# Channel-major second queries, unread products on TensorE, ternary magnitudes in twelve pieces, half of the sixth norm on ScalarE, second powers earlier

## What was changed

The second queries are computed channel-major: their bias, divided by the weight's scale, is multiplied by a diagonal matrix of each token's inverse scale and is accumulated in PSUM with the integer product, and the evacuations (one channel half on ScalarE, one on VectorE) leave each token's scale to the exponential. The second half of the queries is computed inside the attention, between its second and third scores. `keep_busy` has TensorE wait for a semaphore and then make products that nothing reads; it stands in most gaps between the stages. The magnitudes of the ternary weights are summed in twelve operations of 512 columns, one for each of twelve attention steps, ahead of the evacuation instead of behind the exponential. The second half of the sixth norm (`layer_norm(5)`) is made on ScalarE, and two table loads of ScalarE are written ahead of their stages. In the third feed-forward the second pair of powers (`rms(1)`) stands ahead of the last two weightings on GpSimd.

```diff
-            sp.wait_ge(w2_abs, 3)
+            load(SQR[:], flat[0:2 * P].partition_broadcast(P), scales_loaded)
+            load(BQR[:], d["bq"].partition_broadcast(P), scales_loaded)
+            sp.wait_ge(w2_abs, W2_PIECES)
...
+            def rstd_offset(n, h, done):
+                half = slice(h * PAIRS, (h + 1) * PAIRS)
+                if h == 0:
+                    pool.wait_ge(ln_ready, B * n)
+                pool.wait_ge(moments_ready, B * n + PAIRS * (h + 1))
+                nc.gpsimd.tensor_scalar(VE[:, half], MV[:, half, 1], LN_EPS, None, ALU.add).then_inc(vareps_ready, 1)
+                nc.gpsimd.tensor_scalar(NMR[:, half], MV[:, half, 0], -1.0, None, ALU.mult).then_inc(vareps_ready, 1)
+                pool.wait_ge(vareps_ready, 2 * n + h + 2 + done)
+                nc.gpsimd.tensor_tensor(RS[:, half], VE[:, half], NEGHALF[:, half], ALU.pow).then_inc(rstd_ready, 1)
+                pool.wait_ge(rstd_ready, 2 * n + h + 1)
+                nc.gpsimd.tensor_tensor(NMR[:, half], NMR[:, half], RS[:, half], ALU.mult).then_inc(ln_offset, 1)
...
-            head_keys(1, K2T)
+            head_keys(1, K2T, range(1))
...
+            head_keys(1, K2T, range(1, 2 * B))
...
-            rstd(5)
+            rstd(5, (0,))
+            rstd_offset(5, 1, 0)
...
                     pool.wait_ge(f2_scaled, 1)
+                    rms(1)
+                    pool.wait_ge(f2_scaled, 2)
                 pool.wait_ge(f2_sq, b + 2)
                 nc.gpsimd.tensor_tensor(H2[:, b, :], H2[:, b, :], LNW[:], ALU.mult).then_inc(f2_weighted, 1)
-            rms(1)
             rstd(6)
-            pool.wait_ge(ln_ready, B * 7)
-            for h in range(2):
-                half = slice(h * PAIRS, (h + 1) * PAIRS)
-                pool.wait_ge(moments_ready, B * 7 + PAIRS * (h + 1))
-                nc.gpsimd.tensor_scalar(VE[:, half], MV[:, half, 1], LN_EPS, None, ALU.add).then_inc(vareps_ready, 1)
-                nc.gpsimd.tensor_scalar(NMR[:, half], MV[:, half, 0], -1.0, None, ALU.mult).then_inc(vareps_ready, 1)
-                pool.wait_ge(vareps_ready, 2 * 7 + 2 * (h + 1))
-                nc.gpsimd.tensor_tensor(RS[:, half], VE[:, half], NEGHALF[:, half], ALU.pow).then_inc(rstd_ready, 1)
-                pool.wait_ge(rstd_ready, 2 * 7 + h + 1)
-                nc.gpsimd.tensor_tensor(NMR[:, half], NMR[:, half], RS[:, half], ALU.mult).then_inc(l7_offset, 1)
+            rstd_offset(7, 0, 1)
+            rstd_offset(7, 1, 2)
...
-            def attention_exp(a, between):
+            def attention_exp(a, scale, between):
...
                         back_out(s - 2)
+                    between(s)
                     if 1 <= s < 2 * B:
...
                                              ps[:, 4:6, :].rearrange("p b n -> p (b n)"), ACT.Copy).then_inc(at_evac, 1)
+                    if s == 0 and a == 1:
+                        query_rows(1)
                     if s < 2 * B:
                         act.wait_ge(at_shift, 16 * a + s + 1)
-                        nc.scalar.activation(EX[:, s % 2], EX[:, s % 2], ACT.Exp, scale=DH ** -0.5).then_inc(at_exp, 1)
-                    between(s)
+                        nc.scalar.activation(EX[:, s % 2], EX[:, s % 2], ACT.Exp, scale=scale(s // 2)).then_inc(at_exp, 1)
...
-                if s in (4, 8, 12):
-                    m = s // 4 - 1
+                i = s - 4
+                if 0 <= i < W2_PIECES:
+                    piece = W2F[:].rearrange("p m n -> p (m n)")[:, i * W2_PIECE:(i + 1) * W2_PIECE]
                     act.wait_ge(w2f_loaded, 16)
-                    nc.scalar.activation(W2F[:, m, :], W2F[:, m, :], ACT.Abs, accum_out=WSUM[:, m:m + 1]).then_inc(w2_abs, 1)
+                    nc.scalar.activation(piece, piece, ACT.Abs, accum_out=WSUM[:, i:i + 1]).then_inc(w2_abs, 1)
             copy_ln(2)
-            attention_exp(0, sum_w2)
+            attention_exp(0, lambda b: DH ** -0.5, sum_w2)
...
-            for b in range(B):
-                if b % PAIRS == 0:
-                    integers(lnT_psum, PAIRS * 4, lnT_done, (FIRST_HALF, SECOND_HALF)[b // PAIRS])
-                act.wait_ge(q_psum, b + 1)
-                nc.scalar.activation(Q2[:, b, :], ps[:, 2 + b % 2, 0:C], ACT.Copy, scale=DEQ[:, b:b + 1]).then_inc(q_scaled, 1)
-            attention_exp(1, lambda s: None)
+            def query_diag(h):
+                act.wait_ge(rounded, PAIRS * h + 1)
+                for b in range(h * PAIRS, (h + 1) * PAIRS):
+                    nc.scalar.activation(DIAG[:, b, :], IDENT[:], ACT.Copy, scale=INV[:, b:b + 1]).then_inc(q_diag, 1)
+            def query_rows(h):
+                act.wait_ge(q_psum, 2 * h + 1)
+                nc.scalar.activation(LT[:, 0, h * NB:(h + 1) * NB], ps[:, 2 + 4 * h, :], ACT.Copy, scale=SW[:, 0:1]).then_inc(qT_ready[0], 1)
+            query_diag(0)
+            integers(lnT_psum, PAIRS * 4, lnT_done, FIRST_HALF)
+            query_rows(0)
+            query_diag(1)
+            integers(lnT_psum, PAIRS * 4, lnT_done, SECOND_HALF, 4)
+            nc.scalar.preload_act_table_set("natural_log_exp_and_others")
+            attention_exp(1, lambda b: GSC[:, b:b + 1], lambda s: None)
...
+            act.wait_ge(ln_offset, 1)
+            act.wait_ge(ln_ready, B * 5 + PAIRS)
+            for b in range(PAIRS, B):
+                nc.scalar.activation(LN[:, b, :], X[:, b, :], ACT.Identity, bias=NMR[:, b:b + 1], scale=RS[:, b:b + 1]).then_inc(ln_ready, 1)
...
+            nc.scalar.preload_act_table_set("silu_and_others")
...
-            def layer_norm(n, floor=None, after_half=None, halves=(0, 1)):
+            def layer_norm(n, floor=None, after_half=None, halves=(0, 1), on_scalar=()):
...
                     half = slice(h * PAIRS, (h + 1) * PAIRS)
-                    dve.wait_ge(rstd_ready, 2 * n + h + 1)
-                    dve.wait_ge(moments_ready, B * n + PAIRS * (h + 1))
-                    for b in range(h * PAIRS, (h + 1) * PAIRS):
+                    if h not in on_scalar:
+                        dve.wait_ge(rstd_ready, 2 * n + h + 1)
+                        dve.wait_ge(moments_ready, B * n + PAIRS * (h + 1))
+                    for b in range(h * PAIRS, (h + 1) * PAIRS) if h not in on_scalar else ():
                         nc.vector.tensor_scalar(LN[:, b, :], X[:, b, :], MV[:, b, 0:1], RS[:, b:b + 1], ALU.subtract, ALU.mult).then_inc(ln_ready, 1)
...
-                        queries_l2(SECOND_HALF)
+                        query_rows(1)
...
+            dve.wait_ge(scales_loaded, 5 * 16)
+            link(nc.vector.reciprocal(SQR[:], SQR[:]))
+            link(nc.vector.tensor_tensor(BQR[:], BQR[:], SQR[:], ALU.mult))
...
-            layer_norm(4, QMAX * 1e-8)
-            def queries_l2(pairs):
-                for j in pairs:
-                    dve.wait_ge(qT_psum, j + 1)
-                    for k in range(KC):
-                        nc.vector.tensor_scalar(LT[:, k, 2 * j * P:(2 * j + 2) * P].rearrange("p (b t) -> p b t", b=2),
-                                                ps[:, 4 + j % 2, :].rearrange("p (b k t) -> p k b t", b=2, k=KC)[:, k],
-                                                SW[:, k:k + 1], BQ2[:, k:k + 1], ALU.mult, ALU.add).then_inc(qT_ready, 1)
-            queries_l2(FIRST_HALF)
+            def score_scales(half):
+                link(nc.vector.tensor_scalar(GSC[:, half], DEQ[:, half], DH ** -0.5, None, ALU.mult))
+            def query_rows(h):
+                dve.wait_ge(q_psum, 2 * h + 2)
+                nc.vector.tensor_scalar(LT[:, 1, h * NB:(h + 1) * NB], ps[:, 3 + 4 * h, :], SW[:, 1:2], None, ALU.mult).then_inc(qT_ready[1], 1)
+            layer_norm(4, QMAX * 1e-8, score_scales)
+            query_rows(0)
...
-            layer_norm(5, 1e-5, scales_l2)
+            layer_norm(5, 1e-5, scales_l2, on_scalar=(1,))
             dve.wait_ge(f2_scales, 2)
...
+            def keep_busy(bank, producer, count, n=2):
+                pe.wait_ge(producer, count)
+                for _ in range(n):
+                    nc.tensor.matmul(ps[:, bank, :], IDENTB[:], CAUSAL[:].rearrange("p a t -> p (a t)"), start=True, stop=True)
...
+            for n in range(2):
+                keep_busy(5, wkv_guess, 2 * n + 2)
+            for n in range(3):
+                keep_busy(5, yT_ready, n + 1)
...
+            keep_busy(2, f0_h, 2 * NH0 - 1)
+            keep_busy(2, f0_hi, 2 * NH0 - 1)
+            keep_busy(2, f0_h, 2 * NH0)
+            keep_busy(2, f0_lo, 2 * NH0 - 1, 1)
...
-            def transpose_q(pairs):
-                for j in pairs:
-                    pe.wait_ge(q_scaled, 2 * j + 2)
-                    if j >= 2:
-                        pe.wait_ge(qT_ready, 2 * (j - 1))
-                    for i in range(2):
-                        for k in range(KC):
-                            last = nc.tensor.transpose(ps[:, 4 + j % 2, (i * KC + k) * P:(i * KC + k + 1) * P],
```

(107 more changed lines are left out.)

## What the kernel has to compute

```python
def _qdq(x):   # per token (or per output channel), 8 bits
    s = jnp.maximum(jnp.max(jnp.abs(x), axis=-1, keepdims=True) / 127.0, 1e-08)
    return jnp.clip(jnp.round(x / s), -127.0, 127.0) * s
def _L2_xattn_ref(x, cond, wq, bq, wkv, bkv, wp, bp):
    q = _qdq(x) @ _qdq(wq).T + bq
    kv = cond @ wkv.T + bkv
    ...
    attn = jax.nn.softmax(jnp.einsum('bnhd,bmhd->bhnm', q, k) * scale, axis=-1)
    o = jnp.einsum('bhnm,bmhd->bnhd', attn, v).reshape(B, N, C)
    out = _qdq(o) @ _qdq(wp).T + bp
def weight_quant(w):   # third feed-forward: ternary weights
    s = 1.0 / jnp.clip(jnp.mean(jnp.abs(wf)), EPS, None)
    return (jnp.clip(jnp.round(wf * s), -1.0, 1.0) / s).astype(w.dtype)
def _L2_ffn_ref(x, w_gate, w_up, w_down, ln_weight):
    h = jax.nn.silu(bit_linear(x, w_gate)) * bit_linear(x, w_up)
    h = rms_norm(h, ln_weight)
    return bit_linear(h, w_down)
x = x + jnp.tanh(g_xattn[0]) * _L0_xattn_ref(8, 128, 256, ..., _layernorm(x, axis=-1), ctx_2048)
x = x + jnp.tanh(g_ffn[0]) * _L0_ffn_ref(_layernorm(x, axis=-1), ...)
x = x + jnp.tanh(g_xattn[1]) * _L1_xattn_ref(_layernorm(x, axis=-1), ctx_2048, ctx_2048)
x = x + jnp.tanh(g_ffn[1]) * _L1_ffn_ref(_layernorm(x, axis=-1), ...)   # 32 experts, 6 per token
x = x + jnp.tanh(g_xattn[2]) * _L2_xattn_ref(_layernorm(x, axis=-1), ctx_2048, ...)
x = x + jnp.tanh(g_ffn[2]) * _L2_ffn_ref(_layernorm(x, axis=-1), ...)
x = x + jnp.tanh(g_xattn[3]) * _L3_xattn_ref(_layernorm(x, axis=-1), ...)
x = x + jnp.tanh(g_ffn[3]) * _L3_ffn_ref(_layernorm(x, axis=-1), ...)
```

## Baseline

| what | before |
|---|---|
| median of 3 runs | 703.01 us (700.69 to 703.2) |
| the profiled execution: time, span | 703.51 us, 701.7 us |
| mean granted TensorE clock | 0.948 |
| TensorE busy | 607.6 us (87%) |
| VectorE busy | 501.8 us (72%) |
| ScalarE busy | 336.3 us (48%) |
| GpSimd busy | 298.7 us (43%) |
| share of TensorE in the chain that ended last | 51%, of which L1979 and L1988 (experts) 38% |

### Profiler output for the unedited kernel

One profiled execution on the slowest core, in us unless ns is written; L12 is line 12 of the kernel. 1 busy time (PEld: TensorE's weight loads), 2 busy tenths in 40 slices (PEclk: granted clock), 3 DMA queues, 4 the chain that ended last, 5 costly groups with the idle time before them and its releaser, 6 DMA issues.

```text
span 701.7 us, 9919 instructions
## 1 busy us (share of the span) xinstructions
PE 607.6 (87%) x3300; PEld 441.3 (63%) x3313; DVE 501.8 (72%) x886; ACT 336.3 (48%) x527; POOL 298.7 (43%) x261
## 2 busy tenths in 40 slices
PE   4988988998799999999999999994798746599785
PEld 3556765554577888888888888872455422477553
DVE  6997767898584666656575756558689698863796
ACT  3863354777533334334333333322476528544684
POOL 4001323233424666655666666552123345710154
PEclk9998999999799999999999999997799979899998
DMA  8810003500206234433333443003000000000001
GB/s 279 314 61 30 1 1 115 213 1 1 92 0 203 106 130 128 148 121 116 127 105 134 125 151 107 30 1 90 1 1 1 1 2 0 1 1 0 1 13 48
DMA packets 26792, 52.62 MB, mean 75 GB/s; under 512 B 3218, under 2 KB 15588, under 8 KB 26372
## 3 DMA queue, kind: packets, MB, share of 16 engines
q1 hardware_dynamic: 26756, 52.17, 21.9%
HBM read 49.40 MB, written 2.76 MB: 74 GB/s over the span
## 4 chain that ended last, share of the span: by engine, by line
PE 51%; DVE 12%; ACT 6%; issue 2%; POOL 2%; DVEq 0%; ACTq 0%; POOLq 0%
PE ps L1979 25%; PE ps L1988 13%; PE ps L1883 2%; PE ps L1745 1%; PE ps L2101 1%; PE ps L2085 1%; DVE EX L1354 1%; DVE MX L1351 1%; ACT EX L938 1%; DVE T L1685 1%; PE ps L2122 1%; PE ps L2108 1%; PE ps L2134 1%; PE ps L2171 1%; POOL X L627 1%
## 5 line engine op out<-in xcount | busy, mean ns | idle before, releaser
L714 POOL TENSOR_TENSOR HE<-HE,CE 128x512 f32<-128x512 f32 x64 | 103.6, 1619 | 103.2 <-DVE HE L1467 96.7
L962 ACT ACTIVATE SGE<-ps 128x512 f32<-128x512 f32 x68 | 40.7, 598 | 158.9 <-PE ps L1979 158.9
L1467 DVE TENSOR_TENSOR HE<-SGE,ps 128x512 f32<-128x512 f32 x68 | 46.4, 682 | 86.3 <-ACT SGE L962 86.2
L1979 PE MATMUL ps<-LH,WH 128*128 128x512 f32 x272 | 84.3, 391 | 0.0
L1979 PE MATMUL ps<-LH,WL 128*128 128x512 f32 x272 | 83.8, 389 | 0.0
L1979 PE MATMUL ps<-LL,WH 128*128 128x512 f32 x272 | 83.8, 389 | 0.0
L1473 DVE TENSOR_TENSOR HLE<-HE,HHE 128x512 fp32r<-128x512 f32 x64 | 51.1, 799 | 15.4 <-ACT HHE L969 15.4
L1979 PEld LDWEIGHTS ps<-LH,WH 128*128 128x128 f32 x272 | 51.3, 189 | 10.7
L1979 PEld LDWEIGHTS ps<-LL,WH 128*128 128x128 f32 x272 | 51.2, 188 | 10.7
L1979 PEld LDWEIGHTS ps<-LH,WL 128*128 128x128 f32 x272 | 51.1, 188 | 10.6
L717 POOL TENSOR_TENSOR WL<-RAWE,WH 128x768 fp32r<-128x768 f32 x30 | 56.9, 1896 | 0.0
(11 more groups left out here) (322 smaller groups left out, 1296.4 us busy)
## 6 DMA issues: line engine op xcount, KB each, us to landing
CE<-comb SPq DMA_DIRECT2D x32, 512.0 KB, 3.9
RAWE<-in_moe SPq DMA_DIRECT2D x34, 384.0 KB, 4.4
W2F<-in_w SPq DMA_DIRECT2D x1, 3072.0 KB, 13.4
W2S<-in_w SPq DMA_DIRECT2D x8, 384.0 KB, 4.4
RAWGU<-in_wgu SPq DMA_DIRECT2D x1, 1408.0 KB, 6.4
X<-in_x SPq DMA_DIRECT2D x2, 512.0 KB, 3.8
CTXT<-in_ctxT SPq DMA_DIRECT2D x1, 1024.0 KB, 5.1
CTX<-in_ctx SPq DMA_DIRECT2D x1, 1024.0 KB, 8.5
```

The costliest lines, as they stand in the source:

```text
L714: nc.gpsimd.tensor_tensor(HE[:, g], HE[:, g], CE[:, slot, g * NB:(g + 1) * NB], ALU.mult).then_inc(ce_done, 1)
L962: nc.scalar.activation(SGE[:, q], ps[:, 2 * q, :], ACT.Silu).then_inc(silu_done, 1)
L1467: nc.vector.tensor_tensor(HE[:, q], SGE[:, q], ps[:, 2 * q + 1, :], ALU.mult).then_inc(up_done, 1)
L1979: last = nc.tensor.matmul(ps[:, 2 * q + m, :], w[:, slot, (2 * m + k) * P:(2 * m + k + 1) * P], x[:, k, g * NB:(g + 1) * NB], start=n == 0 ...
```

## On the chip

The kernel now needs 1.1% less time.

The change took 695.04 us (median of 4 runs, 694.6 to 696.55) against 703.06 us of the kernel before in the same comparison: a ratio of 0.989, 95% interval 0.9865 to 0.9916, 8.0 us faster. The profiled execution's span is 692.7 us, 9.0 us less than before.

A forecast was written before the change was run, and what follows sets the result against it. Outside the expert loop no engine is full, so the chain of short stages sets the end; gains of 3 + 5 + 2 + 3 = 13 us give 690 us, range 684 to 697.

The forecast's parts named there:

- Twelve pieces, 3 us: First attention: 512-column sums of magnitudes nearly fit ScalarE's 0.61 us wait; gain 3 us.
- the estimate of 4 us for three sums: First attention: three sums of magnitudes in ScalarE's chain were estimated to lose about 4 us.
- Queries, 5 us: Second attention: without token-major scaling and transposes, 3 us from an earlier start and 2 us of the slow start.
- its slow first steps: Second attention's start: 8.7 us where two steps at 3.3 take 6.6; 2 us counted as gain.
- this hold: Second attention: the queries' second half still holds ScalarE before the first exponential; 3 us counted for the start.
- Sixth norm and table load, 2 us: Sixth norm: second half off VectorE saves about 1.3 us, the 1.28 us table load leaves the chain; together 2 us.
- Unread products, 3 us net: Gaps between stages: products keep TensorE's clock up in some of about eight, nearly 0.9 us per transpose group; net 3 us.
- a delay by up to two products: Gaps between stages: unread products delay real work by up to two products each, counted within the net 3 us.
- the wait for the last maximum: Before the feed-forward's second transposes: one group of products waits for the last maximum, counted within the net 3 us.
- The earlier powers, nothing: Third feed-forward: the powers moved earlier are hidden behind TensorE and gain nothing.
- The rival, 705 us: Some thirty places: products at half clock cost 0.5 us each, eating all gains; slower by over 0.5% had chance 0.04.

## Looking back

### Why the prediction was right, and which of its steps failed

The forecast was 690 us (684 to 697), 13 us faster, as the sum of four gains: 3 us from summing the magnitudes in twelve pieces, 5 us from the channel-major queries, 2 us from the sixth norm and its table load, 3 us net from the unread products. The change measured 695.04 us against 703.06: faster, in the range, but by 8.0 us. Of the 5 us that are missing, the products are 3, the queries 1.6 and the sixth norm 1; 0.5 us came from a place that the sum didn't have. The range held because it was wide enough for that.

**The main cause is the shorter chains of the two attentions, above all the second queries, and not the clock that the unread products hold up.** With the new queries alone the kernel took 699.27 us against 703.38, a ratio of 0.995 (0.9928 to 0.9973). With the whole change but three big sums instead of twelve pieces it took 697.22 us. With the whole change but none of its unread products it took 695.67 us, as good as the change itself. By the traces: pieces 2.95, queries 3.4, GpSimd's masks out of VectorE's way 0.5 (not run alone), the third feed-forward's table load 1.0 (not run alone): 7.9 us of the measured 8.0, without anything from the products. That the sum comes so close is in part luck: elsewhere the trace without products is 1.2 us shorter than that of the kernel before (ahead of the first attention) and 1.6 us longer (in the third feed-forward), which no edit explains.

**Twelve pieces, 3 us: right.** The stretch from the first to the last exponential of the first attention went from 53.36 to 50.41 us, and back to 53.36 with three sums. The mechanism was as told: ScalarE waits 0.61 us for TensorE at every step, and a piece of 0.62 us and its 0.19 us of readout nearly fit there, while a sum of 1.90 us doesn't. No run left the sums out altogether, so what the pieces still cost is not shown, nor the estimate of 4 us for three sums.

**Queries, 5 us: the mechanism right, one cost left out.** The 5 us were 3 for an earlier start of the second attention and 2 for its slow first steps. With the new queries alone the way from the experts' last evacuation to the first exponential fell from 23.64 to 22.36 us: 1.28 instead of 3. The first scores did start 2.55 us earlier. But the first exponential, which used to start as soon as its input was there, now started 1.30 us later than that, behind ScalarE's evacuation of the second half of the queries. The prediction named this hold and took nothing off for it. The slow steps were worth more than 2 us: the first two took 4.82 and 4.73 us in the kernel before and the next ones 3.15, which is 3.25 us. About 0.9 us of that was TensorE's wait for VectorE's query evacuations (from 501.64, the end of the first exponential, to 502.50). The rest was its clock, which was granted at 0.50 from 502.1 to 508.9 us; eight transposes took 1.94 and 1.81 us there instead of 1.09, and four score products 2.08 instead of 1.13. In none of the seven traces with the new queries did the clock fall inside this attention, against one trace of the kernel before. So part of the queries' gain does come through TensorE's clock, without any unread product.

In the change the way to the first exponential and the attention together got 5.0 us shorter (23.64 to 20.75 and 51.79 to 49.65), of which the queries alone give 3.4. The rest are 1.1 us from products ahead of it and 0.5 us from GpSimd's key masks, which ran beside VectorE's scale of four columns and stretched it to 0.99 us from 0.17. The prediction had no term for the masks. The Trainium skill, "SBUF — State Buffer", section "Who interferes with whom", says that a `tensor_scalar` can, in its two-port modes, take the port pair that VectorE shares with GpSimd and that whichever of the two comes second then blocks fully; the trace agrees, as the 0.99 us end with the mask. The prediction also missed another cost: an exponential with a scale per token takes 1.14 us instead of 1.05, and as ScalarE sets the pace of these steps the stage pays 1.1 us for it (49.65 against 48.54 us with one scale for all). On this the Trainium skill, "ScalarE: Activation LUTs", section "What ACT_TABLE_LOAD costs", says that each operand given as a column adds about 93 ns to an activation; the trace agrees with 90 ns.

**Sixth norm and table load, 2 us: the norm's half failed.** The prediction had about 1.3 us from the second half of the norm, taken off VectorE, and let the table load's 1.28 us leave the chain. Without products the stretch from the first scaled output projection to the third feed-forward's first silu fell from 16.64 to 15.61 us. All of this 1.03 us is the load. To the first transposes the way took 11.70 us before and 11.69 after, so the norm gave nothing to them: they belong to the first half, which VectorE makes as before. The second half was ready 1.4 us sooner (3.59 us behind the start of the first transposes instead of 5.00), but the silus behind it came no faster: 21.96 us from first to last before, 22.00 in the change. The load used to start after a wait of 1.04 us for the first product; written ahead, it runs beside that product, as soon as ScalarE's evacuations are done. It did not leave the chain: in the change the load runs at 568.42, and the silu starts at 569.71, the moment the load ends. Written ahead, a load still comes behind what its engine does before it. Products ahead of the transposes gave another 0.7 us (14.92 us in the change).

**Unread products, 3 us net: the step that failed.** They were to keep the clock up in about eight gaps at 0.9 us each, with small delays. The clock did rise (0.948 to 0.976; 0.957 without them), but the time didn't follow: 695.04 us with, 695.67 without, runs overlapping. They gained 1.1 us ahead of the second attention and 0.7 us at the sixth norm. They lost up to 2.0 us at the router and 2.0 us ahead of the third feed-forward's second matmul, where 1.0 to 1.7 us came back in the following transposes and evacuations. The prediction took two losses into account, a delay by up to two products and the wait for the last maximum; it missed that the waits of a group also change the order of real work. At the router the transposes of the first half of the tokens used to run, at half clock, in a gap that cost nothing; behind a wait for the second half they are all in the chain. From the last update of x to the experts' first product the kernel took 10.20 us with products and waits out, 11.73 with the waits alone, and 11.78, 12.00 and 12.38 in three traces with both: the order is about 1.5 us of the loss, the products 0.05 to 0.65. In the change the clock was 0.50 before the first product there and stayed there under them. With just the products and waits of these two places out the kernel took 694.16 us (692.75 to 695.12), no worse than the change.

**The earlier powers, nothing:** no stretch of the third feed-forward got shorter that the products don't explain, as forecast. They were not run alone.

**The rival, 705 us**, with products at half clock eating the gains, did not come: by the traces of the change and of the kernel without them they lost 4.1 us in the two worst places and won 3.5 us in three others.

### What to carry to other kernels

Ask of an operation in a busy chain whether it can be cut so that each piece fits into a wait the engine has anyway; that paid in full here (2.95 us). A higher mean clock is no gain by itself: a filler pays only where the gap ends in TensorE work on the chain and no real work could have run in it, and its waits must not stand ahead of work that was ready earlier. Work taken off an engine is worth something only where the next step waits for that work: half a norm made elsewhere gave nothing, as the first silu waits for the other half. When a scale is moved into another instruction, price it in the engine that sets the pace there.

### What the runs showed of the hardware that was not expected

- TensorE's clock falls at other places in each execution of the same code, enough to move a stage by over a microsecond. The first exponential of the first attention started at 119.92 us in the kernel before and at 118.77 in the change, which looks like a gain. With the queries alone, which change no more than one small load ahead of it, it started at 118.63, and with the change but for the router's products, the same code as the change up to there, at 119.93. The granted clock of the kernel before was 0.84 and 0.74 from 100 to 108 us, that of the change 1.00. The Trainium skill, "TensorE: Matmul & The Clock Gate", Part 1, section "What's actually happening", calls the point at which the clock changes run-variable; these traces agree, with 1.2 us between two executions of the same code. A difference below that between two single traces should not be put down to an edit, unless it comes back in further traces, as the 3.24 us steps of the second attention and the 14.92 us ahead of the silus do.
- The kernel before lost TensorE's clock inside its second attention: after 0.11 us of work between 500 and 502 us it ran the next 6.8 us at 0.50. This is one trace of that kernel.
- Unread products behind a clock that has fallen run at half clock themselves: at the router seven of them took 3.48 us. The sixteen transposes behind them took 2.63 us, against 3.65 us with the waits alone.
- Four columns on VectorE took 0.99 us beside a GpSimd operation and 0.17 us alone.
